# Attention output kept token by token: the layernorm from PSUM, turned by transposing transfers

## The edit

The attention of a tile is computed with tokens on partitions: a chunk of 128 tokens of the queries is the stationary operand and each block of `kvbd` the moving one, eight matmuls of 128 columns into two of the PSUM banks 0 to 3. VectorE takes mean and variance per token from PSUM by batch-norm statistics, ScalarE normalizes 128 x 1024 from PSUM to bfloat16, and a transposing transfer on SyncE's queue turns it to features on partitions. ScalarE applies weight and bias per feature, and VectorE forms the gate product with the gate projection straight from PSUM. The output bias is added to the input rows by GpSimd, which also starts some weight loads at other points; some folds of W1 on VectorE move. The matmuls for mean and variance are gone.

```diff
...
@@ -94,16 +87,16 @@
     xr = [at("xr0", 4096, F32, W2O + 32 * KB), x1_sb]
-    sq2 = [at("sq2_%d" % i, T, BF16, W2O + 52 * KB + KB * i) for i in range(2)]
     lnb = at("lnb", 4096, BF16, W2O + 56 * KB)
-    q_sb = at("q_sb", 4096, BF16, HO)
-    xc2 = at("xc2", 4096, BF16, HO + 8 * KB)
-    ub = [at("ub%d" % i, T, F32, HO + 16 * KB + 2 * KB * i) for i in range(3)]
+    q_own = at("q_sb", 4096, BF16, HO)
+    q_second = at("q_second", 4096, BF16, W2O + 56 * KB)
+    z_tm = [at("z_tm%d" % i, 1024, BF16, HO + (8 + 2 * i) * KB) for i in range(4)]
+    zf = at("zf", 4096, BF16, HO + 16 * KB)
     bo_b = at("bo_b", 1024, F32, HO + 28 * KB)
     zb = [at("z%d" % i, T, F32, o) for i, o in enumerate((
-        W2O + 28 * KB, W2O + 30 * KB, W2O + 48 * KB, W2O + 50 * KB, W2O + 54 * KB,
-        HO + 22 * KB, HO + 24 * KB, HO + 26 * KB))]
+        W2O + 48 * KB, W2O + 50 * KB, W2O + 52 * KB, W2O + 54 * KB,
+        HO + 24 * KB, HO + 26 * KB, SO, SO + 4 * KB))]
     e1_sb = at("e1_sb", 4096, BF16, E1O)
...
@@ -171,6 +164,9 @@
         return buf.ap().rearrange("p (u c) -> p u c", c=D)
+    def q_of(t):
+        return q_second if t == 1 else q_own
...
@@ -341,28 +338,20 @@
-        def attn(t, j):
-            b = turn("at", t, j)
-            e.wait_ge(a_q, 8 * t + j + 1)
-            e.matmul(b, kvbd[:, j * 128:(j + 1) * 128], ch(q_sb, j), start=True, stop=True,
-                     skip_group_check=True).then_inc(p_at, 1)
-        def mean2(t):
-            if t:
-                e.wait_ge(a_m2, t)
-            e.wait_ge(a_q, 8 * t + 8)
-            for k in range(8):
-                mm = e.matmul(bank(0), mk[:, k:k + 1].to_broadcast([128, 128]), ch(q_sb, k),
-                              start=(k == 0), stop=(k == 7), skip_group_check=True)
-            mm.then_inc(p_m2, 1)
-        def stats2(t, c):
-            if c == 0 and t:
-                e.wait_ge(a_r2, 2 * t - 1)
-            e.wait_ge(a_s2, 8 * t + c + 1)
-            e.matmul(bank(1), jm[:], sq2[c % 2][:], start=(c == 0), stop=(c == 7),
-                     skip_group_check=True).then_inc(p_s2, 1)
+        def attn(t, u):
+            n = 4 * t + u
+            if u == 0:
+                e.wait_ge(a_q, 8 * t + 8)
+            if n == 0:
+                e.wait_ge(v_kvc, 3)
+            if n >= 2:
+                e.wait_ge(a_z, n - 1)
+            for p in range(8):
+                mm = e.matmul(bank(2 * (n % 2) + p // 4, (p % 4) * 128, 128),
+                              q_of(t)[:, p * T + u * 128:p * T + (u + 1) * 128],
+                              kvbd[:, p * 128:(p + 1) * 128], start=True, stop=True,
+                              skip_group_check=True)
+            mm.then_inc(p_at, 1)
@@ -427,38 +416,28 @@
             proj(b, wq_sb, ln1[0], j).then_inc(p_q, 1)
-        e.wait_ge(v_kvc, 5)
-        mean2(0)
+        attn(0, 0)
+        attn(0, 1)
         for t in range(NT):
             if t == 0:
                 e.wait_ge(d_l1[1], 16)
             elif t < 7:
                 e.wait_ge(d_l1[(t + 1) % 2], 16 * ((t + 1) // 2 + 1))
             for j in range(8):
-                if t == 0:
-                    attn(0, j)
                 if t < 7:
                     b = turn("q", t + 1, j)
                     proj(b, wq_sb, ln1[(t + 1) % 2], j).then_inc(p_q, 1)
                 else:
                     ffn1(0, j)
-                if t == 0:
-                    stats2(0, j)
+                if t == 0 and j in (1, 3):
+                    attn(0, 2 + j // 2)
             if t == 0:
                 e.wait_ge(d_w["wu"], 16)
             for c in range(8):
                 b = turn("u", t, c)
                 proj(b, wu_sb, ln1[t % 2], c).then_inc(p_u, 1)
-                if t < 7:
-                    if c == 1:
-                        mean2(t + 1)
-                    if c >= 2:
-                        attn(t + 1, c - 2)
-                    if c >= 4:
-                        stats2(t + 1, c - 4)
-            if t < 7:
-                attn(t + 1, 6)
-                attn(t + 1, 7)
+                if t < 7 and c % 2 == 0:
+                    attn(t + 1, c // 2)
             if t == 0:
@@ -471,14 +450,13 @@
                 mm.then_inc(p_o, 1)
-                if t < 7 and g < 4:
-                    stats2(t + 1, g + 4)
         for jc in range(8, NHC):
             ffn1(0, jc)
         for c in (4, 5, 6, 7):
             turn("y0", 0, c - 4)
+        e.wait_ge(a_z, 32)
         n = 0
@@ -598,9 +576,9 @@
                 e.wait_ge(d_cst, 16)
-            if t:
-                e.wait_ge(p_at, 8 * (t - 1) + j + 1)
-            e.activation(ch(q_sb, j), bank(bank_of[("q", t, j)]), AF.Relu,
+            if t and j == 0:
+                e.wait_ge(p_at, 4 * t)
+            e.activation(ch(q_of(t), j), bank(bank_of[("q", t, j)]), AF.Relu,
                          bias=bqs[:, j:j + 1]).then_inc(a_q, 1)
@@ -617,33 +595,27 @@
-        def mean2(t):
-            e.wait_ge(p_m2, t + 1)
+        def normed(t, u):
+            n = 4 * t + u
+            e.wait_ge(v_m2, n + 1)
+            e.activation(rst2[:, u:u + 1], mv2[:, 2 * u + 1:2 * u + 2], AF.Ln,
+                         bias=eps_c).then_inc(a_r2, 1)
+            e.wait_ge(a_r2, 2 * n + 1)
+            e.activation(rst2[:, u:u + 1], rst2[:, u:u + 1], AF.Exp, scale=-0.5).then_inc(a_r2, 1)
+            e.wait_ge(v_n2, n + 1)
             if t:
-                e.wait_ge(v_at, 8 * t)
-            e.copy(mu2[:], bank(0)).then_inc(a_m2, 1)
-        def square2(t, c):
-            e.wait_ge(v_at, 8 * t + c + 1)
-            if 8 * t + c >= 2:
-                e.wait_ge(p_s2, 8 * t + c - 1)
-            e.activation(sq2[c % 2][:], ch(xc2, c), AF.Square).then_inc(a_s2, 1)
-        def evict_u(t, c):
-            e.wait_ge(p_u, 8 * t + c + 1)
-            n = 8 * t + c
-            if n >= 3:
-                e.wait_ge(v_pr, n - 2)
-            e.activation(ub[n % 3][:], bank(bank_of[("u", t, c)]), AF.Identity,
-                         bias=bus[:, c:c + 1]).then_inc(a_u, 1)
-        def rstd2(t):
-            e.wait_ge(p_s2, 8 * t + 8)
+                e.wait_ge(d_z[u], 16 * t)
+            e.activation(z_tm[u][:], psum[:, (n % 2) * 1024:(n % 2 + 1) * 1024], AF.Identity,
+                         bias=nb2[:, u:u + 1], scale=rst2[:, u:u + 1]).then_inc(a_z, 1)
+        def affine(t, c):
+            if c == 0:
+                for u in range(4):
+                    e.wait_ge(d_z[u], 16 * t + 16)
             if t:
-                e.wait_ge(v_z2, 8 * t)
-            e.activation(rs2[:], bank(1), AF.Ln, bias=eps_c).then_inc(a_r2, 1)
-            e.wait_ge(a_r2, 2 * t + 1)
-            e.activation(rs2[:], rs2[:], AF.Exp, scale=-0.5).then_inc(a_r2, 1)
+                e.wait_ge(v_pr, 8 * t - 8 + c + 1)
+            e.activation(zb[c][:], ch(zf, c), AF.Identity, bias=lnbs[:, c:c + 1],
+                         scale=lnws[:, c:c + 1]).then_inc(a_zb, 1)
...
@@ -692,34 +667,35 @@
             evict_q(0, j)
-        mean2(0)
         for t in range(NT):
             if t:
                 rstd3(t - 1)
+            else:
+                normed(0, 0)
+                normed(0, 1)
             for j in range(8):
-                if t == 0:
-                    square2(0, j)
                 if t < 7:
                     evict_q(t + 1, j)
                 else:
                     evict_h(0, j)
+                if t == 0 and j in (1, 3):
+                    normed(0, 2 + j // 2)
                 if t and 1 <= j <= 4:
                     norm3(t - 1, j - 1)
+                if t and j >= 4:
+                    affine(t, j)
             if t == 0:
-                rstd2(0)
-            for c in range(8):
-                evict_u(t, c)
+                for c in range(8):
+                    affine(0, c)
+            for u in range(4):
+                if t < 7:
+                    normed(t + 1, u)
                 if t == 2:
-                    scale_row(c)
-                if t < 7:
-                    if c == 1:
-                        mean2(t + 1)
-                    if c >= 3:
-                        square2(t + 1, c - 3)
+                    scale_row(2 * u)
+                    scale_row(2 * u + 1)
             if t < 7:
-                for c in (5, 6, 7):
-                    square2(t + 1, c)
-                rstd2(t + 1)
+                for c in range(4):
+                    affine(t + 1, c)
         for jc in range(8, NHC):
@@ -868,49 +844,40 @@
                          sg[lo:lo + 64, :, :]).then_inc(v_kvc, 1)
-        e.wait_ge(v_kvc, 3)
-        e.reduce_sum(mkf[:], kb, axis=mybir.AxisListType.X).then_inc(v_kvc, 1)
-        e.wait_ge(v_kvc, 4)
-        e.tensor_scalar_mul(mk[:], mkf[:], 1.0 / D).then_inc(v_kvc, 1)
-        def center(t, j):
-            e.wait_ge(p_at, 8 * t + j + 1)
-            if j == 0:
-                e.wait_ge(a_m2, t + 1)
-                if t:
-                    e.wait_ge(v_z2, 8 * t)
```

(176 more changed lines are left out.)

## What the kernel has to compute

```python
def attention(x):                      # x = layernorm(input)
    q = relu(heads(x @ Wq + bq))       # 16 heads of 64
    k = relu(heads(x @ Wk + bk))
    v = heads(x @ Wv + bv)
    u = x @ Wu + bu
    kv = abs_clamp(einsum('bhnd,bhne->bhde', k, v))
    out = merge_heads(einsum('bhnd,bhde->bhne', q, kv))
    out = (out - mean(out)) * rsqrt(var(out) + 1e-5) * ln_w + ln_b   # over the 1024 features
    return (u * out) @ Wo + bo
```

## Where the time went without the edit

| | before |
|---|---|
| time, median of 3 | 1530.53 us (1524.91 to 1530.85) |
| profiled execution's own time | 1526.42 us |
| its span, slowest core | 1524.9 us (cores 1518.9 to 1524.9) |
| TensorE busy | 1502.2 us (99%), 7080 matmuls |
| VectorE busy | 553.5 us (36%) |
| ScalarE busy | 462.7 us (30%) |
| GpSimd busy | 82.5 us (5%) |
| granted TensorE clock, by core | 0.997 to 0.999 |

### Its profile

How to read it: one execution, slowest core, us unless ns; L and a number is a source line. 1 busy time by engine, 2 the same in 40 slices (tenths; PEclk the granted TensorE clock), 3 DMA queues, 4 the chain that set the end, 5 groups by cost and what they waited for, 6 DMA issues and landing times.

```text
span 1524.9 us, 19349 instructions; the slowest of 8 cores (1518.9 to 1524.9 us)
## 1 busy us (share of the span) xinstructions
PE 1502.2 (99%) x7080; PEld 687.5 (45%) x7080; DVE 553.5 (36%) x909; ACT 462.7 (30%) x693; POOL 82.5 (5%) x59
## 2 busy tenths in 40 slices
PE   7999999999999999999999999999999999999999
PEld 4444444444444444444444444444444444444444
DVE  5757211577677887779510100101100101100101
ACT  3667101544654444450130130230230220320310
POOL 0545300000000000000000000000000000000000
PEclk9999999999999999999999999999999999999999
DMA  8668794757664447799402202201211211100201
GB/s 257 200 163 175 141 219 121 159 142 160 162 166 139 119 131 162 153 217 173 133 6 56 83 1 62 76 18 45 76 30 41 69 36 41 63 15 35 63 14 42
DMA packets 131515, 158.60 MB, mean 104 GB/s; under 512 B 94048, under 2 KB 94048, under 8 KB 128352
## 3 DMA queue, kind: packets, MB, share of 16 engines
q1 hardware_dynamic: 126432, 123.81, 29.8%
q0 software_dynamic: 2880, 25.17, 9.8%
q10 hardware_dynamic: 2112, 8.39, 2.0%
HBM read 109.12 MB, written 50.33 MB: 105 GB/s over the span
## 4 chain that ended last, share of the span: by engine, by line
PE 88%; DMA 5%; DVE 3%; issue 2%; ACT 1%; SPq 0%; DVEq 0%; ACTq 0%; POOL 0%; POOLq 0%
PE psum L383 29%; PE psum L375 25%; PE psum L247 13%; PE psum L315 7%; PE psum L470 6%; PE psum L290 5%; DMA w<-w1t 2%; DMA w<-w2t 1%; PE psum L364 1%; PE psum L347 1%; DVE bn L737 1%; PE psum L356 1%; DMA xa<-x 1%; DMA ln<-ln_tm 1%; DVE w L984 1%
## 5 line engine op out<-in xcount | busy, mean ns | idle before, releaser
L383 PE MATMUL psum<-w,h_sb 128*128 128x512 bf16 x2048 | 443.3, 379 | 1.2 <-DVE w L984 1.2
L375 PE MATMUL psum<-l3c,w 128*128 128x512 bf16 x2048 | 443.7, 379 | 0.3 <-ACT h_sb L678 0.3
L678 ACT ACTIVATE h_sb<-psum,cf 128x512 bf16<-128x512 f32 x256 | 175.2, 687 | 651.4 <-PE psum L375 651.4
L383 PEld LDWEIGHTS psum<-w,h_sb 128*128 128x128 bf16 x2048 | 200.3, 98 | 243.1 <-issue 1.7
L375 PEld LDWEIGHTS psum<-l3c,w 128*128 128x128 bf16 x2048 | 200.3, 98 | 242.2 <-issue 0.8
L1002 DVE TENSOR_TENSOR outc<-psum,x_sb 128x512 f32<-128x512 f32 x64 | 43.9, 691 | 626.5 <-PE psum L383 625.2
L247 PE MATMUL psum<-ln,wu_sb 128*128 128x512 bf16 x512 | 118.7, 379 | 0.0
L470 PE MATMUL psum<-wo_sb,prod 128*128 128x512 bf16 x512 | 116.5, 379 | 1.9 <-ACT ub L637 1.4
L247 PE MATMUL psum<-ln,wq_sb 128*128 128x512 bf16 x512 | 113.1, 379 | 0.0
L315 PE MATMUL psum<-keys,ln_tm 128*128 128x512 bf16 x512 | 111.5, 379 | 0.0
L290 PE MATMUL psum<-wk_sb,ln 128*128 128x512 bf16 x448 | 97.8, 379 | 1.9 <-DVE keys L794 1.2
(11 more groups left out here) (88 smaller groups left out, 773.0 us busy)
## 6 DMA issues: line engine op xcount, KB each, us to landing
x_sb<-x_d SPq DMA_DIRECT2D x8, 2048.0 KB, 10.5
out<-outc SPq DMA_DIRECT2D x64, 256.0 KB, 2.0
ln_d<-ln_tm SPq DMA_DIRECT2D x8, 1024.0 KB, 33.3
xa<-x ACTq DMA_DIRECT2D x4, 2048.0 KB, 10.8
xr<-x SPq DMA_DIRECT2D x4, 2048.0 KB, 14.0
x_sb<-x SPq DMA_DIRECT2D x4, 2048.0 KB, 16.8
w<-w1t POOLq DMA_DIRECT2D x8, 1024.0 KB, 10.3
x_d<-xr SPq DMA_DIRECT2D x4, 2048.0 KB, 7.3
```

The source lines that it names most:

```text
L375: mm = e.matmul(b, w[:, k * 512 + (jc % 4) * 128:k * 512 + (jc % 4 + 1) * 128], ch(l3c[t % 2], k), start=(k == 0), stop=(k == 7), skip_gro ...
L383: return e.matmul(bank(b), h_sb[:, jc * T + u * 128:jc * T + (u + 1) * 128], w2_sb[jc // 4][:, (jc % 4) * D + hf * 512:(jc % 4) * D + (hf ...
L678: e.activation(h_sb[:, jc * T:(jc + 1) * T], bank(bank_of[("h", t, jc)]), AF.Gelu, bias=b1s[:, jc:jc + 1]).then_inc(a_h, 1)
```

## Forecast, written ahead of the run

The prediction took TensorE to bound the kernel, busy 1502.2 of 1524.9 us. From 1530.5 us it took 22.7 us of removed TensorE work and added 3 us for the first tile: 1511 us, range 1504 to 1525.

## On the chip

Slower: a run takes 0.84% more time than it did.

The changed kernel took 1547.73 us (median of all its runs, before 1526.32 us). Both kernels also have some runs in which the cores of a die run at a lower clock (five of 13 after), and every comparison here leaves those out. Of the eight runs that are left the median is 1538.6 us (1535.1 to 1548.9), and the ratio to the kernel before is 1.0084, 95% interval 1.0057 to 1.0112: slower by 0.8%, where 1511 us was predicted.

What follows compares the result with a forecast made beforehand.

Steps and rivals of the forecast that it cites:

- transposed quarter: Fourth transposed quarter of a tile's attention output: 3.7 us behind the next input's 8.0 us transpose, landing 12 to 13 us after the last gate projection.
- I take 3 us off: First tile: second chunk pair waits for the first pair's normalization, tile 1's query evictions for the fourth; 3 us lost.
- the way to a slower kernel: Quarters 9 us later in seven tiles block query evictions: TensorE waits 28 us, start-up 6 us more, 1545 us; slower 0.06.
- the room of 5 us: Before ScalarE evicts the next queries: output projection and four free banks give 20.5 us; about 5 us stay over.
- TensorE's saving: Mean and squares matmuls removed, 27.4 us, less attention matmuls growing from 13.7 to 18.4 us: net 22.7 us.
- the 128-column matmul at 72 ns: Attention's 256 matmuls of 128 columns, priced by L329 at 72 ns each: 18.4 us.

## Review

### Why the prediction was wrong

- **The main cause.** The prediction sized a transposed quarter by its time when alone (3.7 us) and took the first tile to lose 3 us in all. In the first tile the quarters run beside GpSimd's loads of W1, which in the kernel before were over, or nearly so, when the next transpose came: its three loads were issued from 273 to 301 us, depending on the core, and its next transpose between 302 and 309 us. Side by side the two slow each other to 47 and 38 us, in some cores and not in others; one wait of TensorE of 37.9 us in core 0, and of 26.0 us in core 6, was the outcome. With the three W1 loads moved into gaps between transposes, and nothing else, the kernel went from 0.8% slower than the kernel before to 1.15% faster (ratios 1.0084 and 0.9885). Four spare transposes beside those loads in the kernel before, used by nobody, took up to 38.1 us, and the load 34.3 us, in two of eight cores, and 26 us in a third.
- **The step that failed.** "I take 3 us off" for the first tile. The reasoning looked at the chain and not at what else was in flight. It named slow transposes as the way to a slower kernel, but as a delay in each of seven later tiles; the long one came once, in the first: 37.9 us of waiting in the slowest core where 3 us had been taken. In later tiles the room of 5 us that it counted held: TensorE waited at most 2.0 us at once for an eviction of their queries or for a gate product. One smaller collision came after the second tile, where the third W1 load met the transposed input of the queries: 7.4 us in core 3, 2.3 to 4.0 us in three more.
- **TensorE's saving was right in kind and a little too small.** The prediction held that what leaves TensorE's queue counts in full, and put it at 22.7 us: the core that was hardly held up (core 2) went from 1524.0 to 1499.3 us. One term was too high, the 128-column matmul at 72 ns; by the rows of the chain it measured 57 ns, which makes the saving 26.5 us.
- **The time is that of the slowest of eight cores.** A long delay in two cores of eight is enough, and which two changes from run to run: the slowest core was at 1534 us or above in all eight runs compared, while the median core was at 1521 us and the fastest at 1496. The prediction reasoned about one core.
- **A second loss, smaller.** The bias additions were counted as free on GpSimd. In two cores of the changed kernel a one-column instruction of VectorE took 9.04 us instead of 0.16 us beside four such additions, and TensorE waited 8.5 us at once. The Trainium skill, "SBUF — State Buffer", section "Who interferes with whom", says that a VectorE instruction with two SBUF inputs contends with a GpSimd instruction that reads SBUF. The trace agrees: beside additions of 2.3 us each this instruction usually took up to 2.3 us. The wait over all four additions came only where they began 0.02 us after GpSimd had issued a W1 load. It is not the main cause: the two slowest cores had none, the two that had it came to 1524 us, and with the loads cleared, putting the additions later gained nothing (0.992 against 0.9885). But moving the loads took this loss away together with the collision, so what they brought is not split between the two. A kernel with the additions put later and the first two loads left beside the quarters, at ratio 1.0094, does not split it either: a load was issued right before the additions there, and every core had one such instruction of 6.7 to 11.3 us.
- **The clock added little.** In core 0's 37.9 us wait the granted clock fell to 0.50, the 1.2 GHz level, and stayed there from about 295 to 340 us; most of that passed while TensorE had nothing to do. Waits and saved work explain 22.9 of the 26.3 us by which that core grew, which leaves 3.4 us for it.
- **What stays open.** Why the two transfers collide badly in one core and mildly in the next, within microseconds of the same order, was not settled, nor what lets GpSimd's additions shut out VectorE behind the issue of a load. With the loads cleared the slowest core of the profiled run is still at 1517 us, the fastest at 1502; 3.9 to 5.3 us of it is a wait for the folds of W1 at the start of the feed-forward stage, in seven cores and not in the fastest; between those folds VectorE waits up to 12.4 us for W1 loads that were not moved. The rest was not traced. The two kernels were not measured side by side: in medians the three moved loads brought 1538.6 to 1517.4 us, 1.4%, and by the ratios to the kernel before, which was itself slower beside the second (1532.2 against 1526 us), 2%.

### What to carry to other kernels

When a change puts a new transfer on the path, list what else is in flight at that moment, in every stage and above all the first, and price it by a row in which both run together; a transposing transfer took 3 us alone and up to 47 us beside a converting load. Issue loads that nobody needs soon behind the landing of those on the path: three moved loads were worth 1.4 to 2% here. And where the time is that of the slowest of eight cores, look at all eight before and after: the best core shows what the change is worth, the worst what it costs.

### What the runs showed of the hardware

- Transposing transfers from SyncE's queue and 1 MB loads from GpSimd's queue that convert float32 to bfloat16: 3 to 4 us and 8 to 11 us apart, up to 47 and 38 us together. From 290 to 320 us, while TensorE stood still in core 0, the transfer engines' share was 0.77 to 1.74 with only 23 to 68 GB/s moved. In core 2 the same pair took at most 11.5 and 11.8 us. With no W1 load near, the first quarter of a core still took 7.6 to 12.9 us, the fourth 3 us. The Trainium skill, "DMA: Bandwidth & Descriptors", section "Rules for kernel authors", says that a transpose next to ordinary DMAs needs nothing; it says so of corrupted data, and in time these runs show a cost.
- A one-column VectorE instruction with two SBUF inputs beside GpSimd additions of 2.3 us each: 110 of 112 in the changed kernel took at most 2.3 us. In the changed kernel and all variants of it together, ten such instructions took longer, 6.7 to 11.3 us, each until the last of four or eight additions had ended. All ten stood beside additions that GpSimd began 0.02 us after it had issued a W1 load, and no additions begun so were without one. That is a coincidence of ten out of ten, not a cause shown.
- 128-column matmuls behind each other cost 57 ns, each with its own weight load, against 214 ns for 512 columns.
